# Attention scores in four row groups of 32 rows, and value products over their own heads

### What does this kernel compute?

```python
# x: (2, 1024, 256), ctx: (2, 77, 256), 16 heads of 16, 8 experts of width 1024, top 2
xn = layernorm(x)
q, k, v = xn @ Wq.T + bq, ctx @ Wk.T + bk, ctx @ Wv.T + bv      # split into 16 heads
scores = where(mask, einsum('bhqd,bhkd->bhqk', q, k) / 4, -10000)
out = einsum('bhqk,bhkd->bhqd', softmax(scores), v)
x = x + tanh(g_xattn) * (out @ Wo.T + bo)
xn = layernorm(x)
# each token goes to the top 2 of 8 experts by xn @ gate_w.T, weighted by a softmax of the two
x = x + tanh(g_ffn) * sum_e w_e * ((silu(xn @ wg_e.T) * (xn @ wu_e.T)) @ wd_e.T)
```

### What does the change do?

K keeps only two heads side by side for each group of 32 rows (16 rows each), so that one scores matmul takes 32 rows and 2 x 80 columns. The four groups of a half go to four banks of the matmul memory, and one masked copy reads all four. The third group of transposed probabilities moves from bank 5 to bank 4, behind ScalarE's copy of the first group. A value product streams only the two or three heads whose probabilities are in its chunk. As banks 3 and 4 are shared with the first stage's transposes, the turns 0 and 1 of the attention are moved behind all of them; the order of heads in Wv, bv and Wo is permuted on the host to match.

```diff
+RG = 4
+RH = HC // RG
+PR = P // RG
...
-        ps = [ctx.enter_context(nc.psum_tensor(f"ps{n}", [P, 512], F32)) for n in range(8)]
+        ps_low = ctx.enter_context(nc.psum_tensor("ps_low", [P, RG, 512], F32))
+        ps = [ps_low[:, n, :] for n in range(RG)]
+        ps += [ctx.enter_context(nc.psum_tensor(f"ps{n}", [P, 512], F32)) for n in range(RG, 8)]
...
-        kbd = old("kbd", [P, B * KC * HC * KP])
+        kbd = old("kbd", [P, B, KC, RH, KP])
...
@@ GpSimd
-            add_bias(0, 6)
+            add_bias(0, 12)
             subtract(0, 0)
-            add_bias(6, 10)
             subtract(1, 1)
-            add_bias(10, NT)
+            add_bias(12, NT)
...
@@ ScalarE
-                bank, lo, cols = ((3, 0, 512), (4, 4, 512), (5, 8, 256))[n]
+                bank, lo, cols = ((4, 0, 512), (5, 4, 512), (4, 8, 256))[n]
...
@@ TensorE
-            def probs_t(t, u):
-                pe.wait_ge(exp_done, t + 1)
-                for n, (bank, chunks) in enumerate(((3, (0, 1, 2, 3)), (4, (4, 5, 6, 7)), (5, (8, 9)))):
-                    if n == 2 and has(t, 2):
-                        pe.wait_ge(x2_done, t - 1)
+            def probs_t(t, u, n):
+                if n == 0:
+                    pe.wait_ge(exp_done, t + 1)
                     if has(t, 1):
                         pe.wait_ge(pt_done, 3 * t)
-                    for i, j in enumerate(chunks):
-                        mm = pe.transpose(ps[bank][:, i * P:(i + 1) * P], p_sb[u][:, j * P:(j + 1) * P], ident[:, :])
-                    mm.then_inc(pt_ps, 1)
+                if n == 1 and has(t, 2):
+                    pe.wait_ge(x2_done, t - 1)
+                if n == 2:
+                    pe.wait_ge(pt_done, 3 * t + 1)
+                bank, chunks = ((4, (0, 1, 2, 3)), (5, (4, 5, 6, 7)), (4, (8, 9)))[n]
+                for i, j in enumerate(chunks):
+                    mm = pe.transpose(ps[bank][:, i * P:(i + 1) * P], p_sb[u][:, j * P:(j + 1) * P], ident[:, :])
+                mm.then_inc(pt_ps, 1)
...
             def scores(t, u, b):
                 pe.wait_ge(now_done, t + 1)
-                cut = S_HEADS * KP
                 for c in range(KC):
-                    k0 = b * (KC * HC * KP) + c * HC * KP
-                    pe.matmul(ps[c][:, 0:cut], lhsT=q_now[:, u, c, :], rhs=kbd[:, bass.ds(k0, cut)],
-                              start=True, stop=True)
-                    n = HC * KP - cut
-                    mm = pe.matmul(ps[2][:, c * n:(c + 1) * n], lhsT=q_now[:, u, c, :],
-                                   rhs=kbd[:, bass.ds(k0 + cut, n)], start=True, stop=True)
+                    for i in range(RG):
+                        rows = slice(i * PR, (i + 1) * PR)
+                        mm = pe.matmul(ps[i][:, c * RH * KP:(c + 1) * RH * KP], lhsT=q_now[rows, u, c, :],
+                                       rhs=kbd[rows, b, c, :, :].rearrange("p h k -> p (h k)"), start=True, stop=True)
                 mm.then_inc(s_ps, 1)
...
@@ values
-                        v0 = b * (KC * HCH * HC * VW) + (c * HCH + j) * HC * VW
-                        mm = pe.matmul(ps[6][:, c * HC * VW:(c + 1) * HC * VW], lhsT=pt[u][:, c * HCH + j, :],
-                                       rhs=vb_flat[:, bass.ds(v0, HC * VW)], start=(j == 0), stop=(j == HCH - 1))
+                        h0, h1 = heads_of(j)
+                        v0 = b * (KC * HCH * HC * VW) + (c * HCH + j) * HC * VW + h0 * VW
+                        mm = pe.matmul(ps[6][:, (c * HC + h0) * VW:(c * HC + h1) * VW], lhsT=pt[u][:, c * HCH + j, :],
+                                       rhs=vb_flat[:, bass.ds(v0, (h1 - h0) * VW)], start=(c == 0 and j == 0),
+                                       stop=(j == HCH - 1), skip_group_check=True)
...
                 if has(t, 2):
-                    probs_t(t - 2, u)
+                    probs_t(t - 2, u, 0)
+                    probs_t(t - 2, u, 1)
...
                     logits(t - 5, 1 - u, (r - 5) % GT)
+                if has(t, 2):
+                    probs_t(t - 2, u, 2)
...
-            pe.wait_ge(kbd_done, B * KC)
-            attend(0, 0, 0, 0, 0)
             project_q(1, 1, 0, ((2,), (3, 4)))
-            attend(1, 0, 1, 0, 0)
             project_q(2, 0, 1, ((0,), (1,)))
             project_q(2, 1, 1, ((2,), (3, 4)))
+            pe.wait_ge(kbd_done, B * KC)
+            pe.wait_ge(xnt_done, NT)
+            attend(0, 0, 0, 0, 0)
+            attend(1, 0, 1, 0, 0)
...
@@ VectorE
-                for c in range(KC):
-                    dve.copy_predicated(s_sb[u][:, c * HC:c * HC + S_HEADS, 0:NK],
-                                        mask_now[:, u, :].unsqueeze(1).to_broadcast([P, S_HEADS, NK]),
-                                        ps[c][:, 0:S_HEADS * KP].rearrange("p (h k) -> p h k", k=KP)[:, :, 0:NK])
-                n = HC - S_HEADS
-                for c in range(KC):
-                    cp = dve.copy_predicated(s_sb[u][:, c * HC + S_HEADS:(c + 1) * HC, 0:NK],
-                                             mask_now[:, u, :].unsqueeze(1).to_broadcast([P, n, NK]),
-                                             ps[2][:, c * n * KP:(c + 1) * n * KP]
-                                             .rearrange("p (h k) -> p h k", k=KP)[:, :, 0:NK])
+                cp = dve.copy_predicated(s_sb[u][:, :, 0:NK].rearrange("p (i h) k -> p i h k", i=RG),
+                                         mask_now[:, u, :].unsqueeze(1).unsqueeze(1).to_broadcast([P, RG, NH // RG, NK]),
+                                         ps_low[:, :, 0:L_COL].rearrange("p i (h k) -> p i h k", k=KP)[:, :, :, 0:NK])
...
             for t in range(2):
-                attend(t, 0, t)
                 take_q(t + 1)
                 take_v(t)
+            for t in range(2):
+                attend(t, 0, t)
             take_q(NG - 1)
```

More of the change, by code:

```diff
@@ L31 @@
 VW = DK + 1
-S_HEADS = 512 // KP
+RG = 4
+RH = HC // RG
+PR = P // RG
 NEG_FILL = -10000.0
@@ L42 @@
 W_MAT = KC * FI
-L_COL = S_HEADS * KP
+L_COL = KC * RH * KP
 V_COLS = 512 // HCH // 16 * 16
@@ L114, in moe_block @@
         blk = old("blk", [P, HC])
+        blk2 = old("blk2", [P, RH])
         bm = old("bm", [P, HCH, HC])
@@ L453, in _ @@
             for c in range(KC):
[L454 to L457, removed]
+                pool.tensor_tensor(kbd[:, 1, c, :, :], kt[:, c, KP:2 * KP].unsqueeze(1).to_broadcast([P, RH, KP]),
+                                   blk2[:, :].unsqueeze(2).to_broadcast([P, RH, KP]), ALU.mult).then_inc(kbd_done, 1)
             def fill(t, u):
@@ L698, in _ @@
                     normalise(2 * m + u, u)
-            exps(0, 0)
             for t in range(NT - 2, NT):
@@ L704, in _ @@
             transposed(NT - 1, 1)
+            exps(0, 0)
             for t in range(2, 2 * GT):
@@ L981, in _ @@
             for t in (NT - 2, NT - 1):
-                probs_t(t, t % 2)
+                probs_t(t, t % 2, 0)
+                probs_t(t, t % 2, 1)
                 if t == NT - 2:
@@ L986, in _ @@
                     pe.wait_ge(xn2t_done, t - 2)
+                probs_t(t, t % 2, 2)
                 out_t(t - 1, 1 - t % 2)
@@ L1145, in take_k @@
                 for c in range(KC):
-                    dve.tensor_tensor(kbd[:, c * HC * KP:(c + 1) * HC * KP].rearrange("p (h k) -> p h k", h=HC),
-                                      kt[:, c, 0:KP].unsqueeze(1).to_broadcast([P, HC, KP]),
-                                      blk[:, :].unsqueeze(2).to_broadcast([P, HC, KP]), ALU.mult).then_inc(kbd_done, 1)
+                    dve.tensor_tensor(kbd[:, 0, c, :, :], kt[:, c, 0:KP].unsqueeze(1).to_broadcast([P, RH, KP]),
+                                      blk2[:, :].unsqueeze(2).to_broadcast([P, RH, KP]), ALU.mult)\
+                        .then_inc(kbd_done, 1)
             def take_v(b):
@@ L1173, in _ @@
             step(dve.tensor_scalar(bc[:, 0, :], bc[:, 0, :], 0.25, None, ALU.mult))
+            step(dve.tensor_reduce(blk2[:, :], blk[:, :].rearrange("p (i h) -> p h i", h=RH), AX_X, ALU.add))
             assert n_c[0] == DVE_CTX
@@ L1475 @@
 POOL_CONSTS = 22
[L1476 to L1479, removed]
+DVE_CTX = 27
+DVE_KT = 51
+DVE_V = 56
+DVE_GBO = 52
 ROUTE_STEPS = 11
@@ L1494 @@
     w = {k: np.asarray(v) for k, v in inputs.items()}
+    heads = np.arange(D).reshape(KC, RG, RH, DK).transpose(1, 0, 2, 3).reshape(D)
+    w["L0_xattn_Wv"] = w["L0_xattn_Wv"][heads]
+    w["L0_xattn_bv"] = w["L0_xattn_bv"][heads]
+    w["L0_xattn_Wo"] = w["L0_xattn_Wo"][:, heads]
     arrays = {
```

### What does the profiler show before the change?

The page is one execution under the profiler, slowest core; times in us unless marked ns, Lnnn a source line. Parts: engine busy times, 40 slices in busy tenths (PEclk is TensorE's granted clock), DMA queues, the critical chain, the costliest instruction groups (busy, mean ns, idle before and its releaser), DMA issues.

```text
span 547.2 us, 10287 instructions
## 1 busy us (share of the span) xinstructions
PE 496.1 (91%) x3027; PEld 419.0 (77%) x3028; DVE 313.3 (57%) x754; ACT 231.6 (42%) x442; POOL 202.7 (37%) x194
## 2 busy tenths in 40 slices
PE   1898988899996579999999999999999999999990
PEld 0466867778885458898888888888888888888880
DVE  4785777877765555474366375357337536734340
ACT  2535855655665243353254253245225334422220
POOL 6496666558775742212121121213121211312121
PEclk9999999999999599999999999999999999999996
DMA  8910000026113336414433612530451344111101
GB/s 273 346 56 0 1 1 1 2 81 267 40 38 138 119 107 191 122 28 106 108 94 97 183 27 67 145 106 12 111 177 23 93 119 107 20 31 28 30 10 17
DMA packets 21143, 48.19 MB, mean 88 GB/s; under 512 B 3776, under 2 KB 15680, under 8 KB 17792
## 3 DMA queue, kind: packets, MB, share of 16 engines
q1 hardware_dynamic: 13536, 37.63, 20.9%
q0 software_dynamic: 7008, 9.34, 9.4%
q10 hardware_dynamic: 576, 0.95, 0.5%
HBM read 33.77 MB, written 14.66 MB: 88 GB/s over the span
## 4 chain that ended last, share of the span: by engine, by line
PE 72%; POOL 7%; DVE 7%; issue 6%; DMA 3%; ACT 2%; POOLq 1%; DVEq 0%; SPq 0%; ACTq 0%
PE ps L1021 35%; PE ps L1039 18%; PE ps L1028 6%; PE ps L920 4%; PE ps L799 3%; PE ps L888 2%; POOL xs L484 2%; POOL x_all L516 2%; POOL rstd L493 2%; PE ps L840 1%; PE ps L904 1%; POOL p_sb L470 1%; DMA x_all<-in_x 1%; PE ps L859 1%; DVE s_sb L1190 1%
## 5 line engine op out<-in xcount | busy, mean ns | idle before, releaser
L1021 PE MATMUL ps<-w_hi,xt 128*128 128x512 f32 x576 | 173.8, 403 | 2.8 <-DVE xt L1373 2.8
L564 POOL DMA_INDIRECT out<-y,idx x36 | 68.9, 1915 | 262.1 <-DVE idx L1410 262.1
L1021 PEld LDWEIGHTS ps<-w_hi,xt 128*128 128x128 f32 x576 | 103.8, 190 | 23.5 <-issue 3.8
L1039 PE MATMUL ps<-w_hi,ht 128*128 128x256 f32 x576 | 109.7, 284 | 1.2 <-DVE ht L1401 1.2
L1039 PEld LDWEIGHTS ps<-w_hi,ht 128*128 128x128 f32 x576 | 90.7, 189 | 1.4 <-ACT ht L745 1.4
L1021 PE MATMUL ps<-w_lo,xt 128*128 128x512 f32 x288 | 90.9, 397 | 0.0
L1039 PE MATMUL ps<-w_lo,ht 128*128 128x256 f32 x288 | 80.7, 280 | 0.0
L1397 DVE TENSOR_TENSOR hid<-sg,ps 128x512 f32<-128x512 f32 x72 | 49.5, 688 | 52.8 <-ACT sg L741 52.7
L741 ACT ACTIVATE sg<-ps 128x512 f32<-128x512 f32 x72 | 43.3, 601 | 69.7 <-PE ps L1021 69.7
L745 ACT CAST ht<-ps 128x512 fp32r<-128x512 f32 x72 | 42.1, 584 | 68.8 <-PE ps L1039 68.1
L1021 PEld LDWEIGHTS ps<-w_lo,xt 128*128 128x128 f32 x288 | 54.6, 190 | 13.1
(11 more groups left out here) (150 smaller groups left out, 655.2 us busy)
## 6 DMA issues: line engine op xcount, KB each, us to landing
w_raw<-in_wg_t SPq DMA_DIRECT2D x8, 1024.0 KB, 5.3
w_raw<-in_wu_t SPq DMA_DIRECT2D x8, 1024.0 KB, 5.0
w_raw<-in_wd_t SPq DMA_DIRECT2D x8, 1024.0 KB, 4.8
xs_t<-xs SPq DMA_DIRECT2D x37, 132.0 KB, 2.1
xs<-pad_rows SPq DMA_DIRECT2D x20, 132.0 KB, 6.5
x_all<-in_x SPq DMA_DIRECT2D x4, 512.0 KB, 7.2
out<-x_all SPq DMA_DIRECT2D x2, 1024.0 KB, 4.5
xs<-pad_rows POOLq DMA_DIRECT2D x6, 132.0 KB, 2.4
```

The costliest lines, as they stand in the source:

```text
L564: pool.indirect_dma_start(out_rows, bass.IndirectOffsetOnAxis(ap=idx[:, 0:1], axis=0), y[:, :], None, bounds_check=NTOK - 1, oob_is_err=False,
L1021: mm = pe.matmul(ps[2 * h + m][:, :], lhsT=xt[:, part, k * P:(k + 1) * P], rhs=w[:, m, c0:c0 + FI // 2], start=(k == 0 and part == 0 and w ...
L1039: mm = pe.matmul(ps[6][:, 0:D], lhsT=ht[:, part, j, :], rhs=w[:, 2, j * D:(j + 1) * D], start=(j == 0 and part == 0 and w is w_hi[u]), sto ...
```

### How long did it take before?

| what | value |
|---|---|
| median of 3 runs | 552.02 us (551.01 to 554.51) |
| profiled execution, own time | 548.84 us |
| its span | 547.2 us |
| TensorE busy | 496.1 us (91%) |
| VectorE busy | 313.3 us (57%) |
| ScalarE busy | 231.6 us (42%) |
| GpSimd busy | 202.7 us (37%) |
| TensorE busy from 100 to 120 us | 19.55 of 20 us |
| VectorE busy from 100 to 120 us | 14.48 of 20 us |
| GpSimd busy from 100 to 120 us | 10.25 of 20 us |

### What was predicted before the run?

The prediction took a loop through VectorE to set the 14 full attention turns, though TensorE looks full. It summed 12 us (turns) + 3 (value products) - 2 (start) = 13 us saved, giving 539 us, range 532 to 549.

### Faster or slower?

Slower: a run takes 2.2% more time than it did.

The changed kernel took 564.99 us (median of 4 runs, 563.76 to 566.47) against 553.05 us for the kernel before in the same comparison: a ratio of 1.0215, 95% interval 1.0175 to 1.0256. It is slower by about 2%, where 539 us and a gain were forecast. The profiled executions took 563.76 us and, before, 548.84 us.

A forecast was written before the change was run, and what follows sets the result against it.

The forecast's parts named there:

- Row groups side by side, the scores shrink to about 1.0 us: Scores in the attention turns: eight weight loads at 0.13 us each leave about 1.0 of 2.2 us, 1.2 saved.
- The masked copy: In the attention turns: one copy in place of 1.28 + 0.56 us loses three starts, an estimated 0.3 us saved.
- the four added transposes: In the attention turns: residual waited for before the second group, so four more transposes stand behind it, 0.4 us lost.
- Net 1.1 us a turn, 12 us over the 14 turns: Full attention turns: 1.2 and 0.3 saved, 0.4 lost; routing work and row sends hide some, leaving 12 us.
- the loop through VectorE: Attention turns of about 7.8 us: scores, masked copy, maxima, output division and residual were said to set the turn.
- The value product falls from 2.32 to about 1.2 us (ten loads): Mostly beside the loop; counts in two drain turns and the turns splitting the first weights, 3 us saved.
- The late start costs 2 us: Kernel start: scores wait for the last transpose copy and GpSimd's later bias adds delay the fills, 2 us lost.
- The rival named: Attention turns: row groups run one after another, turns keep their length, about 555 us; no chance of its own given.

### Why was the prediction wrong?

**The main cause is TensorE's clock, which the prediction left at full speed: its sum has no term for it.** The change takes streaming out of every attention turn: the scores shrink from about 2.2 to 0.8 us, and the value products stream 34 or 51 columns in place of 136. With so little streamed around waits of about 1 to 3 us, the granted clock falls to 1.2 GHz in or soon after such waits. The value product then takes 4.11 us in place of 2.15, the output projection 1.88 in place of 0.96, and turns that took 7.4 to 9.4 us take 9.6 to 12.4. Five such turns are 12.6 us longer, and the stretch from the last value product to the experts' first transpose, at a mean granted clock of 0.54 in place of 0.82, 3.1 us; all the rest is 0.7 us shorter. That is the 15.0 us between the profiled spans (11.9 us between the medians). What shows it: redundant matmuls in TensorE's long waits, which hold the clock and shorten nothing on the path, brought the changed kernel from 564.99 to 553.78 us, and the one with full-width products from 560.1 to 552.29 us, level with the 552.22 us of the kernel before. Neither half of the change is the culprit alone: the thin products by themselves in the old kernel took 559.9 us, the row groups without thin products 560.1 us. For the thin products it is the thinner stream that lowers the clock: behind the same wait of 1.91 us the old kernel stays at a granted clock of 1.00 with 136 columns and falls to 0.50 with 34 or 51. The row groups also lengthened that wait, to 2.63 us, and for them it stays open which of the two does it. The Trainium skill, "TensorE: Matmul & The Clock Gate", HAM oscillation, tells of a kernel whose repeated waits cool the clock anew each time. That one waited for transfers; here the waits are for ScalarE.

**"Row groups side by side, the scores shrink to about 1.0 us": right in the overlap, lucky in the size.** The row groups ran side by side, eight matmuls in 0.82 us. But the size was reckoned as eight weight loads at 0.13 us, and the trace has 16: by the same reckoning that makes 2.1 us. The 16 loads took 0.58 us in all, 0.04 us each. The masked copy went from 1.84 to 1.58 us, as estimated. The part of the loop from the first transposes behind the residual to the masked copy fell from 3.44 us (111.39 to 114.83 us before) to 2.46 us in a like turn (119.70 to 122.16 us after), with the four added transposes in it. So about 1.2 us came out of this loop, near the 1.1 that was forecast for it.

**"Net 1.1 us a turn, 12 us over the 14 turns": the failed step of the sum.** The prediction took what the loop through VectorE loses for what the turn loses. That loop through the masked copy, the maxima and the residual was the longest only by a little. Right under it lies a second one: transposes of the second normalisation and the output (0.66), value product (2.15), output projection (0.96), residual and moments on VectorE, the power on GpSimd (0.57), the normalisation on ScalarE (0.61). With gaps it is 7.03 us at full clock, and it contains neither scores nor masked copy. Plain turns of the old kernel already took 7.3 to 7.8 us, and three of them fell to 7.03 to 7.25 us: 0.3 to 0.6 us won in each. The seven full turns without a half-clock stretch won 1.7 us together. With the clock held nearly everywhere, row groups and full-width products only tied with the old kernel (552.29 against 552.22 us). So the forecast gain would have been missing even without the clock.

**"The value product falls from 2.32 to about 1.2 us (ten loads)": wrong by a factor of two in counting.** A group of 4 weight-load records in 0.52 us was read as four matmuls. It is two: the code has 32 logits matmuls and the trace 64 records, 160 value matmuls and 320 records. Each float32 matmul is two loads and two streams, so ten matmuls are twenty loads. At 34 or 51 columns they took 2.15 us, 0.108 us a load, where 136 columns took 2.32. The product was within 0.17 us of its loading time already. Thin streams saved these 0.17 us and cost the clock. Nor did the two drain turns (the last two, in which no scores are formed), in which the saving was to count, get shorter: they took 5.78 and 6.08 us in place of 5.31 and 5.96, so the 3 us of this term did not come. The Trainium skill, "TensorE: Matmul & The Clock Gate", LDWEIGHTS (loading the stationary operand), sets a load by its columns over 1.2, an estimate of 0.107 us for 128 columns; the trace agrees with 0.108.

**"The late start costs 2 us": not seen.** With the first two scores taken out from between the Q projections, the last of these started at 40.46 us in place of 42.00. The first value product started 1.8 us sooner (48.24 against 50.02) and the second 0.7 us sooner (55.14 against 55.80). In two other profiled kernels with this start the second one began at 55.55 and 56.49 us, so the start is worth less than 1 us either way.

**The rival named was not the one that came.** Row groups running one after another, 555 us, did not happen. The slower side came through the clock, and at 565 us lies beyond that rival too; the prediction gave it a chance of 0.06 for slower by over 1%.

### What carries over to other kernels?

Before taking streaming out of a TensorE-bound stage, look where the engine waits in each turn: a wait that is harmless beside wide matmuls can drop the clock once the work around it is thin, and the work behind it on TensorE then takes nearly twice as long (2.15 and 4.11 us for the same value product). Read the granted clock of short stretches, since busy time rises when the clock falls. And before summing what a loop loses, write down the next loop under it and its length; only the difference is to be won.

### What did the runs show of the hardware that was not expected?

- The same wait of 1.91 us left the clock at 1.00 in the kernel with 136-column products and was followed by 0.50 in the kernel with 34- and 51-column products, at nearly the same recorded busy time (2.09 and 2.29 of the 4 us that hold most of the wait, 4.00 and 3.80 of the next 4).
- Ten value products took 2.15 us with 34 or 51 columns and 2.32 us with 136, so the wider stream cost 0.17 us; put back into the changed kernel it brought the time from 564.99 to 560.1 us.
- The clock does not fall at the same places in every execution of the same instructions. Two profiled kernels with row groups and full-width products have the same instructions up to 76 us of the span; from 40 to 50 us one had a granted clock of 1.00 and the other, with redundant matmuls only in later waits, 0.67.
- GpSimd's power on a single column takes 0.57 us as a rule, and 2.44 to 2.60 us in three turns of each kernel, in all of which VectorE subtracts 2048 columns at that time (in the changed kernel from 76.67 us for 2.28 us, with the power from 76.91 us for 2.45 us). These turns hold the longest of TensorE's waits, in both kernels. That the one causes the other is not tested here.
